# Eight attention heads normalised together, and three bias rows added as products with ones

## The chip, the cores and the metric

The kernel runs on one core of one Trainium2 chip. The metric is the device time of one execution in microseconds (us). A core has five engines, each with its own instruction queue that is worked off in order: TensorE (PE; weight loads are listed as PEld), VectorE (DVE), ScalarE (ACT), GpSimd (POOL) and SyncE (SP). They meet only at semaphores.

## The reference, cut to what matters

Four batches of 1152 tokens (1024 image patches and 128 text tokens) with 64 features go through an embedding, a self-attention, a product-key memory attention with eight heads, a causal self-attention and a mixture of eight experts. D is 64. The places that the change touches, in the reference's terms:

```python
# first attention
att = softmax(q @ k.T, axis=-1) * D ** -0.5
h = h + att @ v
# memory: eight heads, causal, k and v gathered from tables by each token's own top 16 keys
sim = einsum('bihd,bjhd->bhij', q, k)
attn = softmax(where(causal, sim, neg), axis=-1)
out = einsum('bhij,bjhd->bhid', attn, v)
h = h + out.transpose(0, 2, 1, 3).reshape(b, n, 8 * D) @ Wo
# second attention, one head
qkv = x @ W_qkv + b_qkv
h = h + softmax(causal(q @ k.T * D ** -0.5)) @ v @ W_proj + b_proj
# experts
logits = x @ gate_w + gate_b
probs = softmax(logits); the two largest weigh the eight experts' outputs
```

## The kernel before, in words

The tokens of a batch are nine tiles of 128 (NT = 9), so the whole run is 36 tiles. Each tile t passes through six chains of work, each written as a generator per engine that yields at the end of a stage:

- `select`: first attention, query products, the top-16 search, which names the table rows (mostly DVE);
- `fetch` and `gather`: 80 indirect DMAs from POOL, scaled on ACT (L1027) and folded on DVE (L1379, L1380), for five of the heads;
- `lookup`: the other three heads computed densely; 24 rounds of products into `lifted` (L797, L799), an exponential on ACT (L1048) and products with a streamed table (L774). DVE makes the masks `closed` (L1396);
- `heads`: the memory attention of tile t (number n = t % 9 + 1 of key tiles) over eight heads g;
- `late`: `front` (the embedding of the next batch's tiles) and `tail` (second attention and experts of the tile before).

In one step s of the loop these run side by side: select(s+3), fetch, gather and lookup(s+1), heads(s), tail(s-1). The order in which one engine takes the stages is fixed when the program is built. `plan` simulates a list scheduling with a duration for each stage (`heads_stages(n)`, `tail_stages(n)` and others; each handover to the next stage costs 0.2) and `run` emits the instructions in that order. No engine can deviate from it on the chip: a stage whose semaphore isn't there yet holds up everything behind it on its engine. Nine steps are one batch; three batches are a hardware loop over the same code, the fourth is written out.

One head of `heads` goes: PE turns the probabilities (L676), ACT copies them (L944), PE multiplies them with the values into 64 columns of PSUM, the context (`context`, L688), DVE takes the reciprocal of the row sum (`row_sum`, L1188) and multiplies the context by it into 64 columns of `cx` (`outcome`, L1427), which frees the PSUM columns (`ctx_read`, waited for at L837). The maximum of the next head's scores (`row_max`, L1181) and its exponential (L955), which also yields the row sum, come before the next turn. There are three forms by n. For n up to 4 (`depth(n) == 2`) two heads' scores lie side by side. For n from 5 to 8 there is one set of scores. For n = 9 (`wide`) the scores fill 1152 of the 1536 PSUM columns; the context has the 384 columns behind them, and the last block of the next head's scores is computed after `ctx_read`. In all three the context of every head is written to the same 64 columns. After the eighth head PE transposes `cx` (L865), ACT copies it, PE multiplies by Wo (L871), DVE adds it to h.

`tail`: the value part of the second attention is multiplied into PSUM (L886), DVE adds the bias `bv`, broadcast to 128 partitions, and stores it (L1465), and PE waits for that and for ACT's q and k (L892) before the scores. b_proj is added to h by DVE (L1474), the gate's bias likewise (L1485). In `select` the reciprocal is multiplied by D ** -0.5 (L1285) before its use.

## Time and profile before

| | |
|---|---|
| median of 3 runs | 5239.86 us (5232.42 to 5244.81) |
| the profiled execution's own time | 5249.23 us |
| its span, first to last instruction | 5247.2 us |
| mean granted clock of TensorE, share of 2.4 GHz | 0.805 |
| PE busy | 4093.3 us, 78% |
| DVE busy | 3326.8 us, 63% |
| ACT busy | 2408.0 us, 46% |
| POOL busy | 3046.5 us, 58% |

Busy time doesn't count semaphore instructions, branches and DMA issues, nor the short hop between an instruction and the next one that waits for its result. A row of the wait list names the waiting instruction's engine, tile and line, then what ended the wait: "DVEq L1187" is the semaphore instruction at line 1187 in DVE's own queue, so one has to read in the code which engine sets that semaphore.

### The profile page before, as it was taken

What the parts mean: (1) busy time and instruction counts of PE and PEld (TensorE: products, weight loads), DVE (VectorE), ACT (ScalarE), POOL (GpSimd) and SP (SyncE); (2) the same over time, 40 slices, a digit from 0 to 9 for tenths busy, and PEclk for the clock granted to TensorE, in tenths of its full rate; (3) what the DMA queues carried; (4) which work ended last, traced back from release to release, by engine and by line L of the source; (5) the groups of instructions that cost most, each with busy time, mean ns of one, the idle gap of its engine ahead of it and who ended that gap; (6) DMA issues with size and microseconds to landing.
All of it is one profiled execution on the core that took longest, in us unless ns stands there. A gap on an engine that the chain in (4) does not pass through costs nothing. (4 is left out here: it accounts for less than half of the span.)

```text
span 5247.2 us, 103637 instructions
## 1 busy us (share of the span) xinstructions
PE 4093.3 (78%) x31740; PEld 3461.6 (66%) x31740; DVE 3326.8 (63%) x13439; ACT 2408.0 (46%) x6341; POOL 3046.5 (58%) x2902
## 2 busy tenths in 40 slices
PE   3465888888885888888787688888788678888885
PEld 2464667666774767777676576766677467777764
DVE  3767666666666766666666666766666666767421
ACT  1343545444543545545454345544444355555531
POOL 1675767555556676566554677755555667775600
PEclk9777877888886878888888677788888688888855
DMA  1332333233332333333322233333333233333400
GB/s 25 86 97 70 98 92 94 82 86 77 88 86 56 94 94 95 85 89 87 80 83 76 72 95 92 97 83 88 75 81 88 58 100 101 107 95 93 98 5 1
DMA packets 262032, 426.45 MB, mean 81 GB/s; under 512 B 103904, under 2 KB 104480, under 8 KB 261472
## 3 DMA queue, kind: packets, MB, share of 16 engines
q1 hardware_dynamic: 164000, 229.42, 15.1%
q0 software_dynamic: 92288, 189.06, 15.0%
q8 instruction: 269, 4.41, 0.4%
q14 instruction: 291, 2.38, 0.2%
q10 hardware_dynamic: 5184, 1.18, 0.1%
HBM read 418.23 MB, written 1.18 MB: 80 GB/s over the span
## 5 line engine op out<-in xcount | busy, mean ns | idle before, releaser
L636 POOL DMA_INDIRECT rows<-kv_table,row_i x2880 | 3027.4, 1051 | 1929.0 <-POOLq L634 1066.0
L797 PE MATMUL lifted_ps<-part,spread 128*128 128x128 bf16 x10368 | 1003.0, 238 | 266.3 <-PEq L792 217.1
L774 PE MATMUL found_ps<-table,weight 128*128 128x128 f32 x6912 | 1078.6, 305 | 4.4 <-PEq L769 4.4
L797 PEld LDWEIGHTS lifted_ps<-part,spread 128*128 128x128 bf16 x10368 | 838.9, 109 | 324.4 <-issue 300.4
L1048 ACT ACTIVATE weight<-lifted_ps 128x512 f32<-128x512 f32 x864 | 513.4, 594 | 1111.8 <-ACTq L1047 1107.5
L774 PEld LDWEIGHTS found_ps<-table,weight 128*128 128x128 f32 x6912 | 958.8, 214 | 19.8 <-issue 9.6
L1027 ACT ACTIVATE rows<-rows,row_w 128x128 f32<-128x128 f32 x2880 | 875.0, 392 | 143.5 <-ACTq L1024 142.0
L799 PE MATMUL lifted_ps<-barred,closed 128*128 128x128 bf16 x3456 | 821.2, 238 | 0.0
L664 PE MATMUL heads_ps<-kT,qmT 64*128 64x512 f32 (+3 forms) x960 | 478.3, 613 | 95.0 <-PEq L826 51.0
L1379 DVE TENSOR_TENSOR rows<-rows 128x1024 f32<-128x1024 f32 x540 | 421.2, 780 | 148.5 <-DVEq L1375 94.2
L688 PE MATMUL heads_ps<-vm,heads_probsT 128*128 128x64 f32 x2880 | 442.6, 310 | 44.5 <-PEq L837 42.0
L688 PEld LDWEIGHTS heads_ps<-vm,heads_probsT 128*128 128x128 f32 x2880 | 416.5, 225 | 86.7 <-issue 86.4
L799 PEld LDWEIGHTS lifted_ps<-barred,closed 128*128 128x128 bf16 x3456 | 374.3, 108 | 0.0
L676 PE MATMUL heads_ps<-ident,heads_probs 128*128 128x128 f32 x1440 | 246.5, 310 | 139.4 <-PEq L673 139.1
L664 PEld LDWEIGHTS heads_ps<-kT,qmT 64*128 64x128 f32 x960 | 183.7, 220 | 232.4 <-issue 209.2
L1181 DVE TENSOR_REDUCE heads_nmax<-heads_ps 128x1 f32<-128x256 f32 (+8 forms) x288 | 236.1, 820 | 144.5 <-DVEq L1180 143.1
L1396 DVE TENSOR_TENSOR closed<-rank,reach 128x1024 bf16<-128x1024 uint16 x432 | 296.0, 686 | 48.2 <-DVEq L1394 46.7
L955 ACT ACTIVATE heads_probs<-heads_ps,heads_nmax 128x256 f32<-128x256 f32 (+8 forms) x288 | 226.9, 788 | 210.3 <-ACTq L954 209.3
L676 PEld LDWEIGHTS heads_ps<-ident,heads_probs 128*128 128x128 f32 x1440 | 188.9, 162 | 155.2 <-issue 152.7
L944 ACT ACTIVATE heads_probsT<-heads_ps 128x512 f32<-128x512 f32 (+3 forms) x480 | 215.0, 489 | 140.2 <-ACTq L962 135.5
L650 PE MATMUL select_ps<-ident,xn 128*64 128x128 f32 x144 | 45.6, 317 | 265.4 <-PEq L649 264.9
L1188 DVE RECIPROCAL heads_rinv<-heads_rsum 128x1 f32<-128x1 f32 x288 | 46.7, 162 | 269.6 <-DVEq L1187 269.3
(207 smaller groups left out, 5504.0 us busy)
## 6 DMA issues: line engine op xcount, KB each, us to landing
table<-slots SPq DMA_DIRECT2D x864, 256.0 KB
rows<-kv_table,row_i POOLq DMA_INDIRECT x2880
out<-outt ACTq DMA_DIRECT2D x36, 32.0 KB
patch<-x_in SPq DMA_DIRECT2D x64, 16.0 KB
w_s<-w SPq DMA_DIRECT2D x2, 256.0 KB, 4.3
posb<-pos SPq DMA_DIRECT2D x1, 256.0 KB, 3.0
b_s<-b SPq DMA_DIRECT2D x1, 256.0 KB, 5.0
keys_bd<-keysT SPq DMA_DIRECT2D x16, 8.0 KB, 1.8
```

Source lines behind the costliest of these rows:

```text
L636: pool.indirect_dma_start(out=rows[:, q % RING, r, :], out_offset=None, in_=kv_table, in_offset=bass.IndirectOffsetOnAxis(ap=row_i[:, i % ...
L664: last = mm(t.ps[:, o + c:o + e], q, k[:, c:e], start=True, stop=not diag)
L676: last = nc.tensor.transpose(t.ps[:, o + j * P:o + (j + 1) * P], t.probs[:, j * P:(j + 1) * P], ident[:])
L688: last = mm(where[:, 0:D], t.probsT[:, j * P:(j + 1) * P], v(j), start=(j == 0), stop=(j == n - 1))
L774: last = mm(found[:, g * P:(g + 1) * P], weight[:, n % 2, m * P:(m + 1) * P], table[:, n % STREAM, m * P:(m + 1) * P], start=(c + m == 0), ...
L797: mm(o, s, part[:, w, g * P:(g + 1) * P], start=(w == 0), stop=False)
L799: last = mm(o, closed[:, half % 2, j:j + 2, :].rearrange("p e s -> p (e s)"), barred[:], start=False, stop=True)
L1027: last = nc.scalar.activation(row, row, ACT.Copy, scale=row_w[:, i % KEPT, g, r:r + 1])
L1048: nc.scalar.activation(weight[:, n % 2, :], lifted[:], ACT.Exp).then_inc(weight_ready, 1)
L1181: V.tensor_reduce(t.nmax[:, g % 2:g % 2 + 1], t.ps[:, o:o + n * P], AX.X, ALU.max, negate=True).then_inc(t.negmax_ready, 1)
L1379: step(V.tensor_tensor(slot[:, 0:n, :], slot[:, 0:n, :], slot[:, n:2 * n, :], ALU.add))
L1396: V.tensor_tensor(closed[:, n % 2, :, :].rearrange("p b (a t) -> p b a t", t=2), rank[:, k, g, half * (KEYS // HALVES):(half + 1) * (KEYS ...
```

## The change

1. The eight heads' contexts are no longer written to the same 64 columns. For n up to 8 head g has columns 64g to 64g+63 of the third PSUM bank, and DVE takes one reciprocal of eight row sums and does one multiplication of 128x512, with the reciprocals broadcast over 64 columns each, after the last head. For n = 9 it does this for four heads at a time. The row sums get eight columns in place of two.
2. PE no longer waits for `ctx_read` after each head: once before the transposes, for n = 9 also after the fourth head.
3. The three biases are one row each in SBUF. PE adds each as a further product of a row of ones (1x128) with the bias row, accumulated onto the product before it. The value part is then stored by ACT behind its q and k; `v1_ready` goes, PE waits once.
4. D ** -0.5 of the first attention goes into the copy of v0 that ACT makes once a batch.
5. The stage lists that `plan` works from follow. For n up to 4 the maximum of the next head stands beside the turn and not after the context; a head has three stages in place of four for n up to 8; a stage for the common outcome is added at the end; the tail has one stage fewer. So all engines' orders are planned anew.

```diff
     if wide(n):
-        head = [turn, ops(pe=both, dve=0.65), ops(pe=0.3, dve=biggest), ops(act=exp)]
+        heads = [stage for g in range(HEADS) for stage in (
+            turn, ops(pe=both, dve=0.6) if g == HALF - 1 else ops(pe=both), ops(pe=0.3, dve=biggest), ops(act=exp))]
     elif depth(n) == 2:
-        head = [turn, ops(pe=both, dve=0.65), ops(dve=biggest), ops(act=exp)]
+        heads = HEADS * [ops(pe=0.11 * n, dve_=biggest, act=copies), ops(pe=both), ops(act=exp)]
     else:
-        head = [turn, ops(pe=both, dve=biggest), ops(dve=0.65), ops(act=exp)]
-    return [ops(pe=1.5, act=1.9), ops(pe=0.23 * n * depth(n), dve=biggest), ops(act=exp)] + HEADS * head \
-        + [ops(pe=0.5, act=0.6), ops(pe=1, dve=0.3), ops(pe=0.05)]
+        heads = HEADS * [turn, ops(pe=both, dve=biggest), ops(act=exp)]
+    return [ops(pe=1.5, act=1.9), ops(pe=0.23 * n * depth(n), dve=biggest), ops(act=exp)] + heads \
+        + [ops(dve=0.9), ops(pe=0.5, act=0.6), ops(pe=1, dve=0.3), ops(pe=0.05)]
...
-    return [ops(dve=2.8), ops(pe=0.2, act=0.3), ops(pe=0.8, act=0.6), ops(dve=0.3), ops(pe=0.2 + 0.23 * n, dve=biggest),
-            ops(act=exp), ops(pe=0.11 * n, act=copies), ops(pe=0.23 * n, dve=0.65), ops(pe=0.2, act=0.3, dve=0.2),
-            ops(pe=0.2, dve=3.2), ops(pe=0.2, act=0.3), ops(pe=2, dve=0.8), ops(act=5), ops(pe=1.8, dve=1.8),
+    return [ops(dve=2.8), ops(pe=0.2, act=0.3), ops(pe=0.9, act=0.9), ops(pe=0.2 + 0.23 * n, dve=biggest),
+            ops(act=exp), ops(pe=0.11 * n, act=copies), ops(pe=0.23 * n, dve=0.65), ops(pe=0.2, act=0.3),
+            ops(pe=0.3, dve=3), ops(pe=0.2, act=0.3), ops(pe=2.1, dve=0.6), ops(act=5), ops(pe=1.8, dve=1.8),
...
-                    if g > 0 and not wide(n):
-                        ctx_read()
-                    context(x, lambda j: vm[:, j, g * D:(g + 1) * D], n, x.tail if wide(n) else x.M)
+                    context(x, lambda j: vm[:, j, g * D:(g + 1) * D], n,
+                            x.tail[:, (g % HALF) * D:] if wide(n) else x.M[:, g * D:])
...
                     if wide(n):
-                        ctx_read()
+                        if g == HALF - 1:
+                            ctx_read()
...
-                mm(y.O[:, 0:D], y.xnT[:], wqkv[:, 2 * D:3 * D], start=True, stop=True).then_inc(qkv1_ready_dve, 1)
+                mm(y.O[:, 0:D], y.xnT[:], wqkv[:, 2 * D:3 * D], start=True, stop=False)
+                mm(y.O[:, 0:D], ones[:], bv[:], start=False, stop=True).then_inc(v1_sum_ready, 1)
...
-                mm(y.O[:, 0:D], ctx1T[:], wproj[:], start=True, stop=True).then_inc(proj_ready, 1)
+                mm(y.O[:, 0:D], ctx1T[:], wproj[:], start=True, stop=False)
+                mm(y.O[:, 0:D], ones[:], bproj[:], start=False, stop=True).then_inc(proj_ready, 1)
...
-                mm(y.M[:, 0:EXPERTS], y.xnT[:], gw[:], start=True, stop=True).then_inc(logits_ready, 1)
+                mm(y.M[:, 0:EXPERTS], y.xnT[:], gw[:], start=True, stop=False)
+                mm(y.M[:, 0:EXPERTS], ones[:], gb[:], start=False, stop=True).then_inc(logits_ready, 1)
...
-                nc.scalar.activation(k1T[:, i * P:(i + 1) * P], y.M[0:D, P:2 * P], ACT.Identity,
-                                     bias=bq[:, 1:2]).then_inc(qk1_copied, 1)
+                nc.scalar.activation(k1T[:, i * P:(i + 1) * P], y.M[0:D, P:2 * P], ACT.Identity, bias=bq[:, 1:2])
+                act.wait_ge(v1_sum_ready, 1)
+                act.sem_inc(v1_sum_ready, -1)
+                copy(v1[:, i, :], y.O[:, 0:D], qk1_copied)
...
-                step(V.tensor_scalar(y.rinv[:], y.rinv[:], D ** -0.5, None, ALU.mult))
...
-                def outcome(g):
-                    row_sum(x, g)
-                    V.tensor_scalar(cx[:, g * D:(g + 1) * D], where[:, 0:D], x.rinv[:], None, ALU.mult)\
+                def outcome(g, n):
+                    row_sum(x, g, n)
+                    V.tensor_tensor(cx[:, g * D:(g + n) * D].rearrange("p (g d) -> p g d", d=D),
+                                    where[:, 0:n * D].rearrange("p (g d) -> p g d", d=D),
+                                    x.rinv[:, 0:n].unsqueeze(2).broadcast_to([P, n, D]), ALU.mult)\
                      .then_inc(x.ctx_read, 1)
...
-                V.tensor_tensor(v1[:, i, :], y.O[:, 0:D], bv[:], ALU.add).then_inc(v1_ready, 1)
-                yield
...
-                step(V.tensor_tensor(hs, hs, bproj[:], ALU.add))
...
-                step(V.tensor_tensor(gate[:, 0, :], y.M[:, 0:EXPERTS], gb[:], ALU.add))
-                step(V.tensor_reduce(gate_sum[:, 1:2], gate[:, 0, :], AX.X, ALU.max))
-                V.tensor_scalar(gate[:, 0, :], gate[:, 0, :], gate_sum[:, 1:2], None, ALU.subtract)\
+                step(V.tensor_reduce(gate_sum[:, 1:2], y.M[:, 0:EXPERTS], AX.X, ALU.max))
+                V.tensor_scalar(gate[:, 0, :], y.M[:, 0:EXPERTS], gate_sum[:, 1:2], None, ALU.subtract)\
```

## Rows read from the trace of the kernel before

**Rows 1.** The page, part 1: busy time, share of the span, instructions of each engine.

```profile
PE 4093.3 (78%) x31740; PEld 3461.6 (66%) x31740; DVE 3326.8 (63%) x13439; ACT 2408.0 (46%) x6341; POOL 3046.5 (58%) x2902
```

**Rows 2.** One line in windows: first and last start of L819, L871, L1055, L1380.

```profile
L819 PE MATMUL heads_ps<-ident,kv x4: 421/421/422, 2071.6 to 2072.2; 128*128 128x128 f32 x4
...
L871 PE MATMUL heads_ps<-wo_s,cx x8: 222/275/275, 2214.6 to 2215.4; 128*128 128x64 f32 x8
...
L819 PE MATMUL heads_ps<-ident,kv x4: 272/272/278, 2218.3 to 2218.6; 128*128 128x128 f32 x4
...
L1055 ACT ACTIVATE kv<-found_ps,w_inv x3: 359/367/368, 2188.8 to 2189.3; 128x128 f32<-128x128 f32 x3
...
L1380 DVE TENSOR_TENSOR kv<-rows x1: 291/291/291, 1818.4 to 1818.4; 128x128 f32<-128x128 f32 x1
...
L819 PE MATMUL heads_ps<-ident,kv x4: 421/421/421, 1819.7 to 1820.3; 128*128 128x128 f32 x4
```

**Rows 3.** Windows of one step each: PE, PEld, DVE, ACT, POOL busy, clock, DMA.

```profile
1585.00:1686.00 101.00, 49.29 (x250) 38.65 (x249) 72.26 (x323) 36.30 (x114) 73.48 (x68) 0.59 0.21 58
...
2072.00:2218.00 146.00, 125.81 (x936) 107.32 (x935) 98.23 (x409) 71.45 (x194) 86.96 (x81) 0.78 0.30 83
...
2665.00:2834.00 169.00, 148.73 (x1255) 125.69 (x1256) 113.17 (x396) 81.78 (x199) 79.62 (x80) 0.91 0.30 84
```

**Rows 4.** Waits of PE: total us, times, longest us.

```profile
PE select_ps L650 <- PEq L649: 264.9, 118, 5.8
PE lifted_ps L797 <- PEq L792: 217.1, 122, 31.9
...
PE heads_ps L688 <- PEq L837: 42.0, 40, 2.7
...
PE select_ps L664 <- PEq L892: 33.9, 15, 6.2
...
PE heads_ps L865 <- PEq L837: 21.0, 9, 3.4
...
PE heads_ps L664 <- PEq L837: 17.1, 17, 2.5
```

**Rows 5.** Groups of DVE: busy us, mean ns, idle before.

```profile
L1427 DVE TENSOR_SCALAR cx<-heads_ps,heads_rinv 128x64 f32<-128x64 f32 x288 | 81.6, 283 | 44.3 <-DVEq L1154 7.8
L1188 DVE RECIPROCAL heads_rinv<-heads_rsum 128x1 f32<-128x1 f32 x288 | 46.7, 162 | 269.6 <-DVEq L1187 269.3 <-DVEq L1154 0.3
L1504 DVE TENSOR_TENSOR select_probs<-select_ps,b_s 128x512 f32<-128x512 f32 x36 | 24.7, 686 | 19.6 <-DVEq L1503 19.6
...
L1465 DVE TENSOR_TENSOR v<-select_ps,bv 128x64 f32<-128x64 f32 x36 | 8.0, 222 | 15.5 <-DVEq L1464 15.4
...
L1485 DVE TENSOR_TENSOR gate<-select_ps,gb 128x8 f32<-128x8 f32 x36 | 5.9, 163 | 19.5 <-DVEq L1484 19.5
```

**Rows 6.** Timeline of DVE, one head's outcome and what follows.

```profile
2005.56 0.16 DVE L1188 RECIPROCAL heads_rinv<-heads_rsum 128x1 f32<-128x1 f32 x1
2005.87 0.28 DVE L1427 TENSOR_SCALAR cx<-heads_ps,heads_rinv 128x64 f32<-128x64 f32 x1
```

**Rows 7.** Timeline near the end: the last tile (n = 9), alone on the core.

```profile
5150.77 0.16 DVE L1188 RECIPROCAL heads_rinv<-heads_rsum 128x1 f32<-128x1 f32 x1 [12.48 <-DVEq L1187]
...
5151.51 0.76 PE L664 MATMUL heads_ps<-kT,qmT 64*128 64x128 f32 x2 [0.89 <-PEq L837]
```

**Rows 8.** Timeline of PE: two short f32 products of the tail.

```profile
2244.20 0.59 PE L913 MATMUL select_ps<-gw,xnT 64*128 64x8 f32 x2
...
3615.17 0.43 PE L907 MATMUL select_ps<-wproj,ctx1T 64*128 64x64 f32 x2
```

**Rows 9.** Groups of ACT and PEld by shape: a 128x64 copy, and weight loads.

```profile
L944 ACT ACTIVATE next_v<-select_ps 128x64 f32<-128x64 f32 x36 | 8.0, 223 | 0.4
...
L688 PEld LDWEIGHTS heads_ps<-vm,heads_probsT 128*128 128x128 f32 x2880 | 416.5, 225 | 86.7 <-issue 86.4
...
L664 PEld LDWEIGHTS heads_ps<-kT,qmT 64*128 64x128 f32 x960 | 183.7, 220 | 232.4 <-issue 209.2
```

More of the change, by code:

```diff
@@ L65 @@
 TOPS = 4
+HALF = HEADS // 2
 TOP_STAGES = 2 * HEADS // TOPS
@@ L326, in build @@
         bq8 = sb("bq8", [D, 1])
-        bv = sb("bv", [P, D])
+        bv = sb("bv", [1, D])
+        ones = sb("ones", [1, P])
         wproj = sb("wproj", [D, D])
-        bproj = sb("bproj", [P, D])
+        bproj = sb("bproj", [1, D])
         gw = sb("gw", [D, EXPERTS])
-        gb = sb("gb", [P, EXPERTS])
+        gb = sb("gb", [1, EXPERTS])
         w1_s = sb("w1_s", [D, EXPERTS, HID])
@@ L412, in scratch @@
             t.nmax = sb(f"{n}_nmax", [P, 2])
-            t.rsum = sb(f"{n}_rsum", [P, 2])
-            t.rinv = sb(f"{n}_rinv", [P, 1])
+            t.rsum = sb(f"{n}_rsum", [P, HEADS])
+            t.rinv = sb(f"{n}_rinv", [P, HEADS])
             t.scores_ready = sem(f"{n}_scores_ready")
@@ L549, in _ @@
                 (wqkv[:], w_qkv), (bq[:, 0:1], b_qkv[0:D].unsqueeze(1)), (bq[:, 1:2], b_qkv[D:2 * D].unsqueeze(1)),
-                (bv[:], b_qkv[2 * D:3 * D].partition_broadcast(P)),
-                (wproj[:], w_proj), (bproj[:], b_proj.partition_broadcast(P)),
-                (gw[:], gate_w), (gb[:], gate_b.partition_broadcast(P)),
+                (bv[:], b_qkv[2 * D:3 * D].unsqueeze(0)),
+                (wproj[:], w_proj), (bproj[:], b_proj.unsqueeze(0)),
+                (gw[:], gate_w), (gb[:], gate_b.unsqueeze(0)),
                 (w1_s[:], w1.rearrange("e d k -> d e k")),
@@ L598, in _ @@
             step(pool.tensor_copy(ident_h[:], ident[:]))
+            step(pool.memset(ones[:], 1.0))
             step(pool.memset(causal[:], 0.0))
@@ L855, in heads @@
                     if wide(n):
-                        ctx_read()
+                        if g == HALF - 1:
+                            ctx_read()
                         if g + 1 < HEADS:
                             head_scores(g + 1, range(8, n))
+                        yield
                     yield
-                    yield
-                if not wide(n):
-                    ctx_read()
+                yield
+                ctx_read()
                 for c in range(4):
@@ L988, in select @@
                     nc.scalar.activation(qk0[:], next_qk0[:], ACT.Copy)
-                    copy(v0[:], next_v0[:], qkv0_moved)
+                    copy(v0[:], next_v0[:], qkv0_moved, scale=D ** -0.5)
                 yield
@@ L1081, in heads @@
                     yield
-                    yield
+                    if wide(n):
+                        yield
                     if g + 1 < HEADS:
@@ L1085, in heads @@
                     yield
+                yield
                 act.wait_ge(headsT_ready, 1)
@@ L1182, in row_max, with row_sum @@
                                 negate=True).then_inc(t.negmax_ready, 1)
-            def row_sum(t, g=0):
-                dve.wait_ge(t.ctx_ready, 1)
-                dve.sem_inc(t.ctx_ready, -1)
-                step(V.reciprocal(t.rinv[:], t.rsum[:, g % 2:g % 2 + 1]))
+            def row_sum(t, g=0, n=1):
+                dve.wait_ge(t.ctx_ready, n)
+                dve.sem_inc(t.ctx_ready, -n)
+                step(V.reciprocal(t.rinv[:, 0:n], t.rsum[:, g:g + n]))
             def front(b, i):
@@ L1284, in select @@
                 row_sum(y)
-                step(V.tensor_scalar(y.rinv[:], y.rinv[:], D ** -0.5, None, ALU.mult))
-                step(V.scalar_tensor_tensor(hs, y.M[:, 0:D], y.rinv[:], hs, ALU.mult, ALU.add))
+                step(V.scalar_tensor_tensor(hs, y.M[:, 0:D], y.rinv[:, 0:1], hs, ALU.mult, ALU.add))
                 layer_norm(hs)
@@ L1435, in heads @@
                 for g in range(HEADS):
-                    yield
-                    if sets == 1 and not wide(n):
-                        if g + 1 < HEADS:
-                            row_max(x, n, g + 1)
-                    else:
-                        outcome(g)
-                    yield
-                    if sets == 1 and not wide(n):
-                        outcome(g)
-                    elif g + 1 < HEADS:
+                    if sets == 2 and g + 1 < HEADS:
                         row_max(x, n, g + 1, (g + 1) % sets * BANK)
                     yield
-                    yield
+                    if wide(n):
+                        if g == HALF - 1:
+                            outcome(0, HALF)
+                        yield
+                    if sets == 1 and g + 1 < HEADS:
+                        row_max(x, n, g + 1)
+                    yield
+                    yield
+                if wide(n):
+                    outcome(HALF, HALF)
+                else:
+                    outcome(0, HEADS)
+                yield
                 yield
@@ L1471, in tail @@
                 row_sum(y)
-                V.tensor_scalar(ctx1[:], y.M[:, 0:D], y.rinv[:], None, ALU.mult).then_inc(y.ctx_read, 1)
+                V.tensor_scalar(ctx1[:], y.M[:, 0:D], y.rinv[:, 0:1], None, ALU.mult).then_inc(y.ctx_read, 1)
                 yield
-                step(V.tensor_tensor(hs, hs, bproj[:], ALU.add))
                 yield
```

12 lines of the change are left out of this document (2 added, 10 removed).

## The prediction

> **What bounds the kernel now.** I read the page first. Its part 1 shows no engine full: PE 78%, DVE 63% [rows 1]. PE's idle time is 5247.2 - 4093.3 = 1153.9 us, and the question is what ends it. The starts of single lines give the frame: PE begins the heads of a tile with n = 6 at 2218.3, 2.9 us after the last product of the tile before began (2215.4), while that tile's lookup had been stored at 2189.3, almost 30 us earlier [rows 2]. For a tile with n = 3 it is the other way: the last gathered row is added at 1818.4 and the heads start at 1819.7 [rows 2]. So the longer heads (n from 4 to 9, 24 of the 36 tiles) are followed at once by the next tile's, and the short ones wait for the gather. But heads is not a chain running free. A step of 146 us for n = 5 holds 126 us of PE and 98 us of DVE work of all chains [rows 3], and every engine takes it in a fixed order, so what counts is which engine comes late at a meeting. PE's waits say it: L649 waits for a layer norm of DVE, L792 for DVE's masks, L837 for DVE having read the context, L892 for DVE's value part. Together 264.9 + 217.1 + 42.0 + 17.1 + 21.0 + 33.9 = 596 us, 52% of PE's idle time [rows 4]. In the other direction DVE stands 269.3 us in 166 waits for a head's context at L1187 [rows 5]; everything behind it in DVE's queue (masks, folds of gathered rows, layer norms) stands with it. The end is thus a chain that changes between PE and DVE, about half and half, with ACT and POOL beside it.
>
> **DVE's share of the change.** One outcome takes 0.31 us from the reciprocal's start to the multiplication's (2005.56 to 2005.87, of which 0.15 is the hop after a result) and 0.28 for the multiplication [rows 6]; 288 of them are 288 x 0.59 = 170 us. Removed too, 36 times each: the scaling of the reciprocal, priced like the reciprocal at 0.31; the value's bias, 0.22; b_proj, 0.22 + 0.15; the gate's bias, 0.16 + 0.15 [rows 5, 6]. That is 36 x 1.21 = 44 us, in all 214 us. Added: a multiplication of 128x512 out of PSUM, which L1504 shows at 0.686 for the same shape [rows 5], with its reciprocal 1.0 us in 32 tiles, and in four tiles two of half that width, for which I take the middle of 0.28 and 0.69: 4 x 2 x 0.8 = 6. Together 38 us; the broadcast of the reciprocals isn't in that row, it could make the multiplication cost anything from half to twice that, -11 to +22 us. Net, DVE loses 176 us, 4.9 per tile. What this is worth is f x 176. By the 52% above I take f = 0.5: 88 us. The ends are 0 (DVE only waits longer at L1187) and 1, 176 us.
>
> **PE's waits.** L837 ahead of the contexts (42.0) and of the last block of scores (17.1) goes, except once per tile of n = 9 [rows 4]. The clearest case is the last tile, alone on the core: its reciprocal starts at 5150.77 and PE's next block at 5151.51, after 0.89 us of waiting, once per head [rows 7]; the changed kernel runs through here six times, 5 us. Part of these 59 us is DVE being late, which f already counts. I take 30 (ends 0 and 59). The 33.9 us at L892 change their owner: PE now waits for ACT, whose wait for the value part stands in front of ACT's exponentials of the lookup. ACT's copy of that shape takes 0.22 [rows 9]. I take a gain of 17; the ends are +34 and a loss of 36 x (0.59 + 0.22) = 29, a product's duration and the copy.
>
> **What PE and ACT get.** Three products of one row each, as two passes each in f32. The nearest rows are the tail's own short ones, 0.43 us for 64 columns and 0.59 for 8 [rows 8]: width isn't what costs there. Nor does the number of rows help: weight loads of 64 rows take 220 ns, those of 128 rows 225 [rows 9]. So 108 x 0.43 = 46 us, 108 x 0.59 = 64 at most. All is inside tails, of which much lies where PE waits anyway; with the half of the chain that isn't DVE's, 46 x 0.48 = 22 us (ends 0 and 64). ACT gets 36 x 0.22 = 8 us; at 46% busy [rows 1] I take 3. The outcome at the end of a tile is longer by 1.0 - 0.59 = 0.41 us, and PE waits there already (21.0 at L865) [rows 4]: where heads follow on heads, 24 x 0.41 = 10 us (ends 0 and 36 x 0.41 = 15). Behind DVE's wait for this last context stands what the plan puts there, but it is one wait per tile instead of eight. The three biases load as one row each and one more POOL memset runs, both before the first tile, beside the other loads of weights; a hop of 0.15 at most, taken as nothing.
>
> **The sum**, against the profiled execution: -88 - 30 - 17 + 22 + 3 + 10 = -100, so 5249.2 - 100 = 5149 us. The median of the runs lies 9.4 below the profiled one (5239.9), so the forecast for the median is 5140 us, 1.9% less.
>
> **The clock.** The granted clock was 0.59 in a step in which PE was busy 49 of 101 us, 0.78 at 126 of 146 and 0.91 at 149 of 169 [rows 3]; these are mixtures of the two levels 1.2 and 2.4 GHz. The sum above leaves it where it is. The Trainium skill (TensorE: Matmul & The Clock Gate, on HAM oscillation) says that idle gaps between bursts of products put the array back to half its clock and that steady work keeps it up; this case's rows go that way. By this rule the shorter run would feed itself: PE's share rises from 78% to 79.5%, the rows' slope from the first to the third is 0.32 of clock for 0.39 of share, so the clock gains 0.012 of 0.805, 1.5% of 4093 us, half of it on the chain, 31 us, and the median would be 5109. By the second and the third row, where 0.02 of share stand beside 0.13 of clock, no such slope can be trusted, so it is kept inside the range.
>
> **Rivals.** (1) The heads chain alone counts. For it speaks that 24 tiles follow each other within 3 us [rows 2] and that the plan drops a whole stage per head. Then each head saves the 0.89 us seen at the end [rows 7]: 24 x 8 x 0.89 = 171, less 10 for the longer last outcome, 5249.2 - 161 = 5088, as a median 5079. Against it: eight heads with n = 5 took 144 us, 18 us each, most of it other chains' work in PE's order [rows 3], and for n from 5 to 8 no exponential waits for an outcome except by position. Chance 0.23. (2) The relief is waited away: DVE comes 0.59 us earlier to the next thing that isn't ready, f near 0. The 269.3 us at L1187 speak for it, PE's 596 us against. Then -30 - 17 + 22 + 3 + 10 = -12, a median of 5228, about the border of no change. Chance 0.10. (3) Slower: PE and ACT become the late ones in the tail. One mechanism: ACT stands in its queue for the summed value part and PE's products at 0.59 are all on the path, so the scores of the second attention, and behind them the lookup's rounds in both queues, shift. Price 64 + 29 + 8 + 15 = 116 us; against it f = 0.3, 53 us, and 15 of L837: +48, as a median 5288. It decides as soon as those costs are on the path whole and 176 f + 30 is under 116, f under 0.49. For it: PE is the fuller engine by its busy time. Against it: tails lie beside heads with slack of their own, and the L892 wait they replace was 33.9 us already. Chance 0.12.
>
> **How the numbers follow.** The forecast's own case has 0.55, with f from 0.25 to 0.8 its own range is 5087 to 5184. About 0.2% (10.5 us) is what can be told from no change here. Faster: 0.55 + 0.23, 0.78. Within: 0.10. Slower: 0.12. For eight in ten the range goes down past rival 1 to 5050 (rival 1 with the clock's 31 us would be 5048) and up to 5245, which leaves out rival 3 and little of rival 2. All orders are planned anew; no row here prices a new order as such, and the width also stands for that.
>
> **What would show it.** In the changed profile: DVE's busy time down by 46.7 + 81.6 = 128 us for the outcomes and 36 x 0.16 to 0.22 each for the four others, some 27, up by 32 for the new pairs, so near 3204 us; the heads' reciprocals 40 instead of 288, their wait at `row_sum` far below 269.3; no wait of PE for `ctx_read` before contexts; PE's waits for layer norms and masks (L649, L792) together 50 or more below 482. If these two stay as they are while DVE's own waits grow, f was near 0. If PE's wait for `qk1_copied` is well above 34 us, or the ones products show more than 0.6 us a pair, rival 3. If the last tile's heads take about 5 us less and steps of n from 5 to 8 fall by 7 us, rival 1. The forecast is wrong if the step lengths change by tens of us in either direction at single n, for then the new order decides and not the work removed.

## The result

| | before | changed |
|---|---|---|
| median of the runs compared | 5237.27 us (4 runs) | 5006.84 us (4 runs, 4991.95 to 5019.42) |
| profiled execution's own time, span | 5249.23, 5247.2 us | 5016.08, 5014.1 us |
| mean granted clock | 0.805 | 0.837 |

The changed kernel takes 0.9562 of the time before, with a 95% interval from 0.9535 to 0.9589: 230 us less. The forecast was 100 us less, and the range ended at 5050. The direction was right, the size was less than half of what was measured.

The changed kernel's page, part 1 (busy time, share of the span, instructions), answers to [rows 1]:

```profile
PE 3973.1 (79%) x31956; PEld 3369.1 (67%) x31956; DVE 3225.6 (64%) x12799; ACT 2409.5 (48%) x6377; POOL 2999.2 (60%) x2903
```

DVE is 101 us less busy and PE 120 us less, although PE executes 216 instructions more. Its groups of DVE show the new pair, which answers to the first two lines of [rows 5] (busy us, mean ns, idle before):

```profile
L1432 DVE TENSOR_TENSOR cx<-heads_ps,heads_rinv 128x512 f32<-128x512 f32 (+1 forms) x40 | 25.5, 638 | 5.9
...
L1194 DVE RECIPROCAL heads_rinv<-heads_rsum 128x8 f32<-128x8 f32 (+1 forms) x40 | 7.8, 195 | 43.5 <-DVEq L1193 43.5
```

288 pairs of 128.3 us have become 40 pairs of 33.3. The wait in front of them fell from 269.3 to 43.5 us, but another one grew, the wait for a head's scores before their maximum, which stood at 143.1 us in 123 waits in the kernel before:

```profile
DVE heads_nmax L1187 <- DVEq L1186: 239.0, 151, 13.4
DVE select_rinv L1194 <- DVEq L1193: 194.3, 67, 10.5
...
DVE heads_rinv L1194 <- DVEq L1193: 43.5, 25, 13.8
```

PE's waits (total us, times, longest), which answer to [rows 4]:

```profile
PE select_ps L653 <- PEq L652: 259.1, 116, 5.7
PE lifted_ps L800 <- PEq L795: 165.6, 125, 31.9
PE heads_ps L667 <- PEq L829: 81.3, 12, 46.7
PE heads_ps L679 <- PEq L676: 77.7, 58, 4.4
...
PE heads_ps L868 <- PEq L840: 28.4, 19, 2.9
...
PE heads_ps L667 <- PEq L840: 6.7, 4, 2.1
...
PE select_ps L667 <- PEq L893: 3.9, 8, 0.5
```

There is no wait ahead of a context any more (L691 with L840 has no row), the tail's wait fell from 33.9 to 3.9 us, and layer norms and masks (L652, L795) together from 482 to 425.

**Where the time went.** The starts of the heads of each tile give it by stretches. From the heads of the first tile to those of the tenth it is 1187 us instead of 1301; the second and third batch take 1183 and 1193 instead of 1249 and 1252; the last, written-out batch, up to its last tile, 967.5 instead of 963. So half of the gain, 113 us, falls before the tenth tile, and nothing in the last batch. Inside a loop, as the mean of two batches, by n (the duration of heads runs from its first product to the end of the last of L871, L874 in the changed kernel; the sums are those of the unrounded times):

| n | 1 | 2 | 3 | 4 | 5 | 6 | 7 | 8 | 9 | sum |
|---|---|---|---|---|---|---|---|---|---|---|
| step before | 101 | 134 | 115 | 137 | 147 | 143 | 145 | 161 | 169 | 1251 |
| step after | 160 | 142 | 104 | 103 | 128 | 126 | 125 | 148 | 152 | 1188 |
| heads before | 89 | 115 | 104 | 134 | 144 | 142 | 143 | 157 | 165 | 1193 |
| heads after | 67 | 68 | 77 | 85 | 123 | 114 | 121 | 144 | 146 | 946 |

Before, heads filled 1193 of a loop's 1251 us, one tile's on the other's. Now they fill 946 of 1188. For n from 5 to 8 a tile now starts right behind its own lookup. One line in windows, for n = 6 (first, median and last duration in ns, first and last start); it answers to the first four lines of [rows 2]:

```profile
L874 PE MATMUL heads_ps<-wo_s,cx x8: 275/275/294, 2101.1 to 2101.9; 128*128 128x64 f32 x8
...
L1058 ACT ACTIVATE kv<-found_ps,w_inv x3: 349/353/356, 2104.7 to 2105.2; 128x128 f32<-128x128 f32 x3
...
L822 PE MATMUL heads_ps<-ident,kv x4: 417/417/417, 2107.4 to 2108.0; 128*128 128x128 f32 x4
```

The tile before ends at 2101.9, the last store of this tile's lookup starts at 2105.2, and heads begin 2.2 us after that. In the kernel before the lookup lay ready for almost 30 us. Over both middle batches, heads with n from 5 to 8 now start 0.3 to 3.7 us behind their own lookup. So heads that are 247 us shorter per loop bring only 63 us per loop.

For n from 5 to 8 the room is used up, but most of the 242 us without heads lies elsewhere: 94 us behind the heads of n = 1, 74 behind n = 2, 26 behind n = 3 and 18 behind n = 4, which is 212 in all. What ends these gaps isn't the lookup alone: n = 3 starts 0.4 us and n = 4 2.6 us after its last gathered row was added, with the lookup stored 29 and 14 us before; n = 5 starts 0.4 us after its last row and 1.4 after its lookup; and for n = 2 the lookup had been ready for 88 us and the last row for 85. The heads of n = 2 stand at the start of the loop's code behind a product of another tile's lookup, and PE waits there for that tile's search:

```profile
1631.33 0.87 PE L761 MATMUL lifted_ps<-ident,above 128*128 128x128 f32 x3 [13.58 <-PEq L759]
1631.99 1.06 PE L822 MATMUL heads_ps<-ident,kv 128*128 128x128 f32 x4
```

This step of n = 1, at the loop's edge, takes 160 us instead of 101, much of it with PE at a low clock (first row below, against the first of [rows 3]). Windows of one step each: length, PE, PEld, DVE, ACT, POOL busy, clock, share of the DMA engines, GB/s:

```profile
1471.90:1632.00 160.10, 94.98 (x647) 81.67 (x646) 107.53 (x472) 51.55 (x148) 83.69 (x83) 0.68 0.24 66
...
2507.00:2654.00 147.00, 131.67 (x1135) 111.07 (x1135) 105.67 (x440) 80.81 (x204) 87.28 (x88) 0.97 0.34 92
```

### The profile page after: what moved, and what is told of

The parts are those of the page before. It is cut to its first block and busy times, and to the rows that moved or that the text cites. A ratio compares the mean times of both kernels' runs of the same rounds, so it can differ in the third digit from the quotient of the medians.

```text
span 5014.1 us, 102579 instructions
## 1 busy us (share of the span) xinstructions
PE 3973.1 (79%) x31956; PEld 3369.1 (67%) x31956; DVE 3225.6 (64%) x12799; ACT 2409.5 (48%) x6377; POOL 2999.2 (60%) x2903
## 3 DMA queue, kind: packets, MB, share of 16 engines
q1 hardware_dynamic: 163574, 229.35, 15.7%
## 5 line engine op out<-in xcount | busy, mean ns | idle before, releaser
L639 POOL DMA_INDIRECT rows<-kv_table,row_i x2880 | 2979.9, 1035 | 1750.6 <-POOLq L637 890.6
L800 PE MATMUL lifted_ps<-part,spread 128*128 128x128 bf16 x10368 | 970.0, 233 | 221.5 <-PEq L795 165.6
L777 PE MATMUL found_ps<-table,weight 128*128 128x128 f32 x6912 | 1037.5, 297 | 9.1 <-PEq L772 8.8
L800 PEld LDWEIGHTS lifted_ps<-part,spread 128*128 128x128 bf16 x10368 | 810.3, 106 | 278.8 <-issue 256.7
L777 PEld LDWEIGHTS found_ps<-table,weight 128*128 128x128 f32 x6912 | 921.5, 207 | 21.7 <-issue 14.3
L802 PE MATMUL lifted_ps<-barred,closed 128*128 128x128 bf16 x3456 | 805.8, 233 | 0.0
L667 PE MATMUL heads_ps<-kT,qmT 64*128 64x512 f32 (+3 forms) x960 | 443.4, 574 | 96.6 <-PEq L829 81.3
L691 PE MATMUL heads_ps<-vm,heads_probsT 128*128 128x64 f32 x2880 | 402.4, 291 | 43.1 <-PEq L686 42.9
L691 PEld LDWEIGHTS heads_ps<-vm,heads_probsT 128*128 128x128 f32 x2880 | 377.7, 207 | 79.1 <-issue 77.5
L1187 DVE TENSOR_REDUCE heads_nmax<-heads_ps 128x1 f32<-128x256 f32 (+8 forms) x288 | 236.4, 821 | 239.5 <-DVEq L1186 239.0
L653 PE MATMUL select_ps<-ident,xn 128*64 128x128 f32 x144 | 45.5, 316 | 259.1 <-PEq L652 259.1
L653 PEld LDWEIGHTS select_ps<-ident,xn 128*64 128x64 f32 x144 | 17.5, 122 | 280.8 <-issue 280.4
```

Source lines behind the costliest of these rows:

```text
L639: pool.indirect_dma_start(out=rows[:, q % RING, r, :], out_offset=None, in_=kv_table, in_offset=bass.IndirectOffsetOnAxis(ap=row_i[:, i % ...
L667: last = mm(t.ps[:, o + c:o + e], q, k[:, c:e], start=True, stop=not diag)
L691: last = mm(where[:, 0:D], t.probsT[:, j * P:(j + 1) * P], v(j), start=(j == 0), stop=(j == n - 1))
L777: last = mm(found[:, g * P:(g + 1) * P], weight[:, n % 2, m * P:(m + 1) * P], table[:, n % STREAM, m * P:(m + 1) * P], start=(c + m == 0), ...
L800: mm(o, s, part[:, w, g * P:(g + 1) * P], start=(w == 0), stop=False)
L802: last = mm(o, closed[:, half % 2, j:j + 2, :].rearrange("p e s -> p (e s)"), barred[:], start=False, stop=True)
```

## The experiments

Which of the change's five parts does it? Two theories stood first. **A**: the removed work (outcomes, waits) brings it. **B**: the new stage lists, and the orders planned from them, bring it. Later a third was needed. **C**: part of it belongs to this one order, and any other order of the same work would do otherwise. All ratios are to the kernel before, with their 95% interval. Per cents between two kernels are differences of these ratios, so of the time before; 1% is 52 us. The interval of such a difference reaches some 0.3 to 0.6% to either side.

### The same work change in two orders

The first kernel has the stage lists of before, and so its order on PE and ACT, instruction for instruction; only the outcomes are batched. The second has the changed kernel's lists and order, and its biases as products, but normalises each head alone, and PE waits for it.

```diff
 e1_batched_old_order (against before)
-                    if g > 0 and not wide(n):
-                        ctx_read()
-                    context(x, ..., n, x.tail if wide(n) else x.M)
+                    context(x, ..., n, x.tail[:, (g % HALF) * D:] if wide(n) else x.M[:, g * D:])
...
-                        outcome(g)
+                        if g == HEADS - 1:
+                            outcome(0, HEADS)
 e2_per_head_new_order (against the changed kernel)
+                    if g > 0 and not wide(n):
+                        ctx_read()
+                    context(x, ..., n, x.tail if wide(n) else x.M)
...
+                    if not wide(n):
+                        outcome(g)
...
-                    outcome(0, HEADS)
```

> The heads' outcomes are batched (one reciprocal and one multiplication for eight heads, for n = 9 two of four; PE waits for them once or twice per tile), but the stage lists, and with them the order of everything else on every engine, are those of the kernel before, and so is the tail. Theory A (the removed work and waits decide): nearly all of the 233 us gain is here, 5237 - 190 or more, so below 5050 us. Theory B (the new order of the shorter chain of heads decides): only DVE's relief shows, 170 - 38 = 132 us by f = 0.5, so 66 us and some of the 59 us of PE's waits: 5237 - 66 - 15, about 5155 us, between 5110 and 5200.

Measured: 5145.46 us, 0.9833 [0.9788, 0.9879].

> The changed kernel in all, its order on PE and ACT unchanged, but every head is normalised alone again: reciprocal, multiplication of 64 columns and PE's wait for it ahead of the next context, placed on DVE right behind the context. Theory A: most of the gain is lost again, about 5007 + 190 = 5197 us. Theory B: the order keeps its gain, DVE's 132 us come back by half and PE waits a little more: 5007 + 66 + 15 = 5088 us, between 5050 and 5120.

Measured: 5166.3 us, 0.9872 [0.9838, 0.9906].

Both halves alone bring something, 1.7% and 1.3% (the second with the biases' part in it), and together (4.4%) more than their sum. e1 came out where B had put it; e2 lies between what A and B had said, so neither holds alone. Where each falls short shows in the waits. Of e1 on DVE, where the outcomes' wait is nearly gone and the wait for scores has taken its place:

```profile
DVE heads_nmax L1182 <- DVEq L1181: 216.3, 124, 13.4
...
DVE heads_rinv L1189 <- DVEq L1188: 59.9, 27, 13.8
```

Of e2, first PE and then DVE. The order has no place for an outcome between two heads, and PE stands for it ahead of the contexts 118.3 us, against 42.0 in [rows 4]:

```profile
PE heads_ps L691 <- PEq L840: 118.3, 61, 5.0
...
PE heads_ps L667 <- PEq L840: 54.2, 24, 5.4
...
DVE heads_rinv L1195 <- DVEq L1194: 166.3, 119, 14.1
```

In a loop e1 takes 1224 us with heads of 1168 in it, e2 1227 with heads of 983. Batching alone leaves heads long and the lists alone make them short, and yet the loop is shorter by much the same in both, 26 and 24 us. With batching under the new lists, heads go on from 983 to 946 and the loop from 1227 to 1188.

### One part alone

```diff
 e3_tail_only: parts 3 and 4 with the tail's list; heads and its lists as before
 e4_heads_only: parts 1 and 2 with heads' lists; tail as before
 e7_products_old_tail_order (against e4): the biases as products, but
-        return [..., ops(pe=0.9, act=0.9), ...]                # one stage fewer
+        return [..., ops(pe=0.8, act=0.6), ops(dve=0.3), ...]  # the tail's list of before
```

> The three biases by products with ones, the value part stored by ACT, the scale in the copy of v0 and the shorter stage list of the tail; the heads with their stages and outcomes as before. If the biases' part is worth what my sum gave it (DVE 44 us by 0.5, L892 17, PE -22, ACT -3) the time is 5237 - 14 = 5223 us. If its DVE slots and the shorter tail let the order improve: 5237 - 70 = 5167 us or below.

Measured: 5193.06 us, 0.9900 [0.9865, 0.9935].

> The heads' part alone with its stage lists; biases, scale and tail as before. If the parts add and the tail's part is small: 5007 + 14 = 5021 us. If the tail's part carries a quarter or more of the gain: 5065 us or above.

Measured: 5109.01 us, 0.9749 [0.9710, 0.9788].

> Heads as changed and the biases as products with ones, but the tail's stage list is that of before (the stage of 0.3 us of DVE for the value part is there, with nothing in it), so the order is that of e4 (5109 us). If the biases' work gave the 102 us between e4 and the changed kernel: 5007 to 5030 us. If the order gave it: e4's 5109 less the small sum of work, 44 x 0.5 + 17 - 22 - 3 = 14, about 5095 us.

Measured: 5094.29 us, 0.9756 [0.9714, 0.9799].

e3 and e4 add up to 3.5% of the 4.4. e7 and e4 share their order and differ by the biases and the scale. By the medians that is 15 us less, by the ratios 4 us more: nothing that can be told from zero, and nothing that speaks against the sum, which had 14 us for these parts (22 of DVE's, 17 for the wait, less 22 and 3). Between e7 and the changed kernel only the tail's stage list differs, and that is 1.9%, 87 us by the medians, for equal work. e3 and e4 each have an order of their own, and what is said of C below holds for them.

### What the products with ones cost

```diff
 e8_ones_thrice (against the changed kernel; each bias is added three times, the order is the same)
+                for _ in range(2):
+                    mm(y.O[:, 0:D], ones[:], bv[:], start=False, stop=False)
                 mm(y.O[:, 0:D], ones[:], bv[:], start=False, stop=True).then_inc(v1_sum_ready, 1)
```

> The changed kernel with each of the three products with ones made three times (the biases are added thrice), order unchanged: 216 product pairs more on PE. By my term (half of a pair's 0.43 us on the path): 216 x 0.43 x 0.48 = 45 us, 5052 us. By rival 3 (whole, at 0.59): 127 us, 5134 us. If they vanish in PE's waits in the tail: 5007 to 5020 us.

Measured: 5066.29 us, 0.9694 [0.9669, 0.9718]: 1.32% or 69 us more for 216 pairs, 0.32 us each (0.23 to 0.41 by the intervals, 0.28 by the medians). At that price the changed kernel's own 108 pairs cost some 35 us, more than half as much again as the 22 of the forecast and inside its ends of 0 and 64. That the first product costs as much as the added ones is assumed here. On PE itself the trace has three pairs of the value's bias in a row at 0.88 us where one took 0.43, both at the full clock, and 1.54 where one took 0.68, both at half of it; over all three biases an added pair lengthens the row by 0.30 us on average. So the run paid about the whole of a pair's time on PE. PE's groups in the changed kernel (busy us, mean ns of one pass; two passes a product) and their weight loads; L889 is the product with 64 rows just before the one of L890:

```profile
L890 PE MATMUL select_ps<-bv,ones 1*128 1x64 f32 x72 | 18.8, 348 | 0.0
L889 PE MATMUL select_ps<-wqkv,xnT 64*128 64x64 f32 x72 | 18.7, 347 | 0.0
...
L916 PE MATMUL select_ps<-gb,ones 1*128 1x8 f32 x72 | 16.7, 302 | 0.0
...
L890 PEld LDWEIGHTS select_ps<-bv,ones 1*128 1x128 f32 x72 | 13.1, 227 | 3.1
L889 PEld LDWEIGHTS select_ps<-wqkv,xnT 64*128 64x128 f32 x72 | 13.1, 226 | 8.1 <-issue 8.1
```

### Which of the lists

The lists changed in two ways for heads: for n up to 4 the maximum of the next head stands beside the turn, and for n from 5 to 8 a stage of 0.65 is gone. Each was undone alone, with the batched outcome kept.

```diff
 e5_narrow_max_behind (against the changed kernel; row_max in a stage of its own behind the context)
-        heads = HEADS * [ops(pe=0.11 * n, dve_=biggest, act=copies), ops(pe=both), ops(act=exp)]
+        heads = HEADS * [turn, ops(pe=both), ops(dve=biggest), ops(act=exp)]
 e6_middle_empty_stage (against the changed kernel; the stage holds no instruction)
-        heads = HEADS * [turn, ops(pe=both, dve=biggest), ops(act=exp)]
+        heads = HEADS * [turn, ops(pe=both, dve=biggest), ops(dve=0.65), ops(act=exp)]
```

> The changed kernel, but for n up to 4 a head has four stages again: turn, context, maximum of the next head, exponential (the changed one has the maximum beside the turn). Nothing is added or removed, only planned otherwise. Before, the heads with n up to 4 took 442 us of a loop's 1251, now 297 of 1188. Theory B1 (this regrouping gave the order its gain): heads of n = 4 go from 85 back to over 110 us and the time goes up by 60 to 140 us, to 5070 to 5150. Theory B2 (since lookups and gathers bound these tiles now, the shorter heads are waited away): within 20 us of 5007.

Measured: 5115.39 us, 0.9784 [0.9760, 0.9808].

> The changed kernel, but for n from 5 to 8 the plan has the stage of 0.65 us of DVE back between the maximum and the exponential, with nothing in it. If the stage that vanished there gave the gain of the order: the heads of n from 5 to 8 go from 122, 114, 121, 144 us towards the 144, 142, 143, 157 of before, and the time by 4 tiles x 4 batches x 5 = 80 us to about 5085 or above. If not: within 20 us of 5007.

Measured: 5068.01 us, 0.9696 [0.9668, 0.9724].

Taken alone this looks like a cause found: the regrouping is worth 2.2%. But the heads of n = 4, expected at over 110 us, went from 85 to 95 only, and their step stayed at 104 us; the loss stood at other n. The next runs made the cause fall.

### The same work in other orders

The plan charges 0.2 for each handover between stages. A little more or less changes no instruction, but gives another order everywhere. The same was done for both kernels, and with one other number each.

```diff
 e9_after_handover_025, e13_after_handover_015 (against the changed kernel)
-HANDOVER = 0.2
+HANDOVER = 0.25          # e13: 0.15
 e10_after_tail_norm_32 (against the changed kernel)
-            ops(pe=0.3, dve=3), ...
+            ops(pe=0.3, dve=3.2), ...
 e11_before_handover_025, e14_before_handover_015 (against before)
-HANDOVER = 0.2
+HANDOVER = 0.25          # e14: 0.15
 e12_before_tail_norm_3 (against before)
-            ops(pe=0.2, dve=3.2), ...
+            ops(pe=0.2, dve=3), ...
 e18_narrow_behind_in_025 (against e9): the edit of e5
```

> The changed kernel with the plan's handover at 0.25 in place of 0.2: same work and stages, another order (on PE 1293 of 5160 listed instructions stand differently). Theory C (any new order moves the time by tens of us, and the changed kernel's is a lucky one): 5050 to 5110 us, as slow as e5 and e6. Theory B (the stage lists' form makes the gain, not this one order): within 25 us of 5007.

> The changed kernel with one number of its tail's list back at the value of before, 3.2 for the layer norm's stage in place of 3: another order (1086 of 5160 on PE). Theory C: 5050 to 5110 us. Theory B: within 25 us of 5007.

> The kernel before with the handover at 0.25: same work and four-stage heads, another order. Theory C (the order of before was an unlucky one): 5140 to 5200 us. Theory B (with four stages and an outcome per head the heads chain holds the time whatever the order): 5210 to 5270 us, loops of 1240 us or more.

> The kernel before with the layer norm's stage of the tail at 3 in place of 3.2: another order (922 of 5109 on PE). Theory C: 5140 to 5200 us. Theory B: 5210 to 5270 us.

> The changed kernel with the plan's handover at 0.15: a fourth order of the same work. If the changed kernel's own order is an ordinary one: 4990 to 5050 us. If it was lucky, as e9 and e10 suggest: 5040 to 5120 us.

> The kernel before with the handover at 0.15: a fourth order. If the structure holds the time: 5200 to 5300 us, above every order of the changed kernel. If order is the larger part: the ranges of the two kernels touch, 5120 us or below.

> e5's regrouping (for n up to 4 the maximum of the next head in a stage of its own behind the context) with the handover at 0.25, to be held against e9 (5115 us). If e5's loss was the regrouping's: e9 + 60 to 110, about 5200 us. If it was an order's chance: anywhere from 5020 to 5160 us.

| order | the kernel before's work | the changed kernel's work |
|---|---|---|
| as given | 1 (5237.27) | 0.9562 [0.9535, 0.9589] (5006.84) |
| norm in the tail moved by 0.2 | e12: 0.9960 [0.9939, 0.9981] (5206.85) | e10: 0.9655 [0.9625, 0.9684] (5047.82) |
| handover 0.15 | e14: 1.0068 [1.0051, 1.0085] (5269.31) | e13: 0.9717 [0.9692, 0.9742] (5090.34) |
| handover 0.25 | e11: 1.0109 [1.0081, 1.0136] (5293.54) | e9: 0.9765 [0.9734, 0.9795] (5114.87) |
| mean | 1.0034 | 0.9675 |

The order alone moves equal work by 1.5% on the left and 2.0% on the right. The two columns don't touch: over these orders the change is worth 3.6%, 188 us. The order that the changed kernel was given is the best of its four, 1.1% under their mean; that of before is 0.3% under its own. So C holds for about 0.8% or 40 us of the 230. With four orders a side that is an estimate. e5, e6, e7 and e18 are four more orders of the changed kernel's work, from stage lists that differ a little; none is faster, and the mean of all eight is 0.9692, by which the luck would be 1.3% or 68 us. The forecasts for these runs missed too: e11 came out above everything expected of it, e12 between its two ranges, e9 just above that of C, e10 just below it.

e18 is the regrouping undone at a handover of 0.25: 5019.06 us, 0.9599 [0.9574, 0.9625], 1.7% faster than e9, where e5 was 2.2% slower than the changed kernel. The same edit has both signs. So e5 didn't show what the regrouping is worth, and neither did e6, whose 1.3% lies inside the spread of the orders. Which of the lists' two edits matters stays open.

### The work change once more, in the other orders

```diff
 e16_batched_in_e11_order: the edit of e1 (against e11)
 e17_per_head_in_e9_order: the edit of e2 (against e9)
```

> e1's work (outcomes batched, everything else as before) in the order of e11 (5294 us). If the work's price doesn't hang on the order: e11 - 90, about 5204 us. If it does: e11 - 30 or e11 - 160.

Measured: 5234.34 us, 1.0015 [0.9996, 1.0035].

> e2's work (each head normalised alone, with PE's wait) in the order of e9 (5115 us). In the changed kernel's order this cost 159 us. If the price is that of the new stage lists: 5115 + 159 = 5274 us. If it is 90 as in the order of before: 5205 us.

Measured: 5240.66 us, 1.0018 [1.0003, 1.0034].

Each has the order of its partner on PE and ACT, so these are pairs in which only the work differs. The mean over the two handovers, 0.2 and 0.25:

| | each head alone | batched | batching is worth |
|---|---|---|---|
| lists of before | 1.0055 (before, e11) | 0.9924 (e1, e16) | 1.3%: 1.67 and 0.94 |
| lists of the change, with its tail | 0.9945 (e2, e17) | 0.9664 (changed, e9) | 2.8%: 3.10 and 2.53 |
| the lists are worth | 1.1% | 2.6% | both 3.9% |

In both orders batching is worth more under the new lists, by 1.4 and by 1.6%. So, by these means, the whole is 69 us for batching in the old lists, 58 for the lists (with the tail) while each head is still normalised alone, and 79 that only both together give. (That is 205 us over these two orders; over the four of the table before it was 188.) The three are not equally sure. The batching's four values come from equal orders, and the two rows differ by more than the values within a row, 0.7 and 0.6. The 58 us compare different orders, two on each side, and 1.1% is less than the 1.5 to 2.0% over which orders alone spread, so that the lists bring something by themselves isn't shown apart from C. In these pairs the loop gets shorter by as much as heads do: heads by 25 and 16 us a loop in the old lists and by 38 and 35 in the new, the loop by 26, 14, 39 and 34. e17 shows the reason again in PE's and DVE's waits: where the plan has no place for the outcome and the work is still there, PE stands for it.

```profile
PE heads_ps L691 <- PEq L840: 98.8, 54, 5.2
...
DVE heads_rinv L1195 <- DVEq L1194: 189.0, 101, 14.1
```

### The plan's norms at their true length

The largest wait of PE is for layer norms, and the plan holds these for shorter than they are. If that were the reason, truer numbers would cut the wait.

```diff
 e15_norms_at_length (against the changed kernel)
-... ops(pe=2.1, dve=3.5) ... ops(pe=0.3, dve=3.1) ... ops(dve=2.8) ... ops(pe=0.3, dve=3)
+... ops(pe=2.1, dve=4.9) ... ops(pe=0.3, dve=4.4) ... ops(dve=4.2) ... ops(pe=0.3, dve=4.4)
```

> The changed kernel with the plan's four stages that hold a layer norm at 4.9, 4.2, 4.4 and 4.4 us in place of 3.5, 2.8, 3 and 3.1, near what the trace shows (4.6 us from the addition to the normalised tile). PE's wait for the norm (259 us at its largest line) should fall below 180. If truer lengths are what the order lacks: below 4990 us. If it is one more order: 5010 to 5110 us.

Measured: 5191.64 us, 0.9925 [0.9900, 0.9950], 3.6% slower than the changed kernel, and PE's wait, which should have gone below 180, is longer than the 259.1 there:

```profile
PE select_ps L653 <- PEq L652: 273.6, 86, 10.2
```

The idea was wrong. Heads got shorter, 934 us a loop, and the loop longer, 1246. 3.6% is more than the 2.2 between the changed kernel and any other order of its work, so truer lengths for some stages and not for the rest made the plan worse here. No kernel of this study was faster than the changed one.

## Why the prediction was wrong, by its own steps

**What bounds the kernel: right, with one thing missed.** Heads on heads for n from 4 up is what the trace showed, and the table of heads durations bears it out. (That the short ones wait for the gather holds for n = 3 and 4; n = 2, at the loop's edge, started 28 us after its last gathered row.) What wasn't asked is how far heads could shrink before something else holds the tile: the distance from the lookup's last store to heads, almost 30 us at n = 6, was in [rows 2]. It was room for far more than the 5 us per tile that the sum spent.

**The work removed: right on average, and that in part by luck.** The terms for the outcomes were 66 of DVE's relief (132 x 0.5), 30 for PE's waits, less 10 for the longer last outcome: 86 us. The four pairs in equal order measured 88 and 49 us in the old lists, 162 and 133 in the new, 108 on average. In the lists that the changed kernel has it is 148, so the term was too small there. The bare durations hold: 288 pairs fell out, the new ones cost 33 us where 32 were expected, the broadcast costs nothing to speak of (0.691 us for the 32 of 512 columns, against 0.686 in [rows 5]; one of the 8 of 256 columns stands below with 0.42), and the bare durations of all DVE instructions fell by 118 us against 123 worked out. Busy time fell by only 101, since instructions that overlap are counted once there, so it ended at 3225.6 and not near 3204. f = 0.5 isn't a constant: 132 f is the term, and with the other 20 us taken off, the pairs give f from 0.2 to 1.1.

**The wait at the value part: mis-sized, small.** 33.9 us became 3.9, a gain of 30 where 17 was taken. ACT's copy takes 220 ns as expected.

**The products: mis-sized, small.** 0.38 to 0.43 us a pair in the trace at the full clock, 0.59 to 0.68 at half of it; on the path about 0.32 each, 35 us instead of 22. The factor 0.48 for what lies on the path was too small, since the added pairs' 0.30 us on PE were paid about whole.

**The failed step is one sentence:** "All orders are planned anew; no row here prices a new order as such, and the width also stands for that." It took zero as the value of part 5 and gave it no end of a range of its own. The runs showed three things in its place. Batching is worth 69 us in the old lists and 148 in the new; these 79 us that only both together give are the largest term that the sum lacked. Why is argued from the waits of e2 and e17: a plan without the slot pays only if the work is gone, and the removed work pays fully only if the plan closes up behind it. The new orders by themselves gave 58 us more, but over two orders a side, inside the spread of orders. And some 40 us, by the four orders a side, are this one order's luck. (69, 79 and 58 are means over two orders and 40 is held against four, so they don't add up to 230 exactly.) The forecast's own last sentence named it, steps that change by tens of us at single n. They did: 59 more at n = 1, 34 less at n = 4, 17 to 20 less for n from 5 to 7.

**Rival 1 (the heads chain alone counts)** was nearer to the time, 5079, and its mechanism was half right. In the last tile, alone on the core, each head without another wait does save what it said. Timeline of the changed kernel there (start, duration, engine, line, wait in brackets), which answers to [rows 7]:

```profile
4902.09 0.18 DVE L1194 RECIPROCAL heads_rinv<-heads_rsum 128x4 f32<-128x4 f32 x1 [13.76 <-DVEq L1193]
4902.41 0.42 DVE L1432 TENSOR_TENSOR cx<-heads_ps,heads_rinv 128x256 f32<-128x256 f32 x1
...
4902.99 0.76 PE L667 MATMUL heads_ps<-kT,qmT 64*128 64x128 f32 x2 [1.05 <-PEq L840]
...
4917.74 0.79 PE L667 MATMUL heads_ps<-kT,qmT 64*128 64x128 f32 x2
...
4918.90 1.36 DVE L1187 TENSOR_REDUCE heads_nmax<-heads_ps 128x1 f32<-128x1152 f32 x1 [13.42 <-DVEq L1186]
...
4933.68 1.36 DVE L1187 TENSOR_REDUCE heads_nmax<-heads_ps 128x1 f32<-128x1152 f32 x1 [13.42 <-DVEq L1186]
```

PE waits 1.05 us after the fourth head and not at all before the block at 4917.74. From one maximum to the next it is 4933.68 - 4918.90 = 14.8 us, against 15.7 before, 0.9 less. But in the loop heads with n from 5 to 8 fell by 13 to 28 us and not by 7, and that was the order: in e1, batched in the old order, they are 1 to 4 us shorter at n from 5 to 7 and 2 longer at n = 8; in e2, each head alone in the new order, 15 to 23 shorter.

**Rival 2** (waited away) saw one thing rightly: DVE's wait moved to the scores, 143.1 to 239.0 us. All the same the pairs in equal order show 49 to 162 us, so not all was waited away. **Rival 3** (slower) is out: the wait at `qk1_copied` is 3.9 us.

**The clock.** It rose from 0.805 to 0.837, by 0.032, where the clock paragraph had 0.012 from the rows' slope. A whole middle batch in windows, before, e1 and changed (columns as above):

```profile
1585.00:2834.00 1249.00, 1013.83 (x7934) 861.42 (x7933) 830.04 (x3357) 600.88 (x1585) 756.42 (x720) 0.81 0.32 85
```

```profile
1560.00:2781.00 1221.00, 990.88 (x7933) 842.79 (x7931) 809.79 (x3233) 601.58 (x1584) 753.76 (x720) 0.83 0.32 87
```

```profile
1472.00:2654.00 1182.00, 971.30 (x7987) 826.38 (x7986) 803.90 (x3190) 600.97 (x1594) 735.76 (x718) 0.86 0.34 90
```

PE does the same work in e1 as before and is busy for 23 us less. The Trainium skill (TensorE: Matmul & The Clock Gate, HAM oscillation) says that idle gaps between bursts put the array back to half its clock; the trace goes that way, shorter idle at a higher clock, and PE's busy time over the whole run fell by 120 us at 216 instructions more, so the sum, which left that feedback out, lacked it too. How much of the 230 us is the clock's own can't be taken apart here, since it is in every pair as well. Nor was it tried to give each head its own columns and yet normalise each alone, without PE's wait; so what DVE's instructions and what PE's waits bring in the 108 us stays together.

## What to carry to other kernels

Where the order of all queues is planned from stage durations, a change to the durations or the list is a change of its own: price it apart, by the same work in both orders and both works in the same order, and allow for a removed piece of work and its removed slot being worth more together than apart, as here. Before an edit of 1 or 2% is credited in such a kernel, nudge one number of the plan a few times on both sides; here equal work spread over 1.5 to 2.0%, and one edit came out at +2.2% in one order and -1.7% in the next. And when a chain shortens, look up how far off the next thing is that it waits for, since that can end the gain before the work removed does.

## What the runs showed of the hardware

A product with a single row costs PE as much as one with 64: L890 takes 348 ns a pass and L889, 64 rows and the same columns, 347. Its weight load of 1x128 takes 227 ns, that of L889 with 64 rows 226, and one of 128x128 in [rows 9] 225. The Trainium skill (TensorE: Matmul & The Clock Gate, Step-by-step: what each phase is for) says that the load's time goes by the columns and not by the rows, and the trace agrees. So a bias as a product with ones cost 0.32 us of the run here, and the DVE additions that it replaced lasted 0.16 to 0.22 us with a hop of 0.15 behind two of them. By these times it is no cheaper; it moves the work to another engine. A DVE multiplication of 128x512 out of PSUM with one operand broadcast took 0.691 us, the addition of that shape without a broadcast (L1504 in [rows 5]) 0.686.
